# Last chunk of each stream in two halves, with rotary tables scaled once and loads, norms and result interleaved with neighbouring stages

## What was changed

- The stages of load and first layer norm become one. Chunks are transposed, copied, rounded and normed in turn.
- In self-attention, each batch's transposes of rows come after the scores of its first tile, and four chunks of the next norm's input are split inside the stage.
- The rotary tables are multiplied by the scales once for each layer and position, during self-attention, and stored in a tensor in device memory (`turns`). Both streams load the scaled tables, and the multiplication at every step is gone.
- The last chunk of each stream goes through the feed-forward as two halves of 256 columns, Z0 and Z1. Z0 is loaded and centred in the last steps of the loop, as soon as its two tiles are written; Z1 follows. The rounding and subtracting of normed values is on VectorE for both, and the low part of the next-to-last chunk's hidden values moves to GpSimd.
- The result stage is dissolved: chunks 0 to 3 are transposed and copied in the last steps of the second stream, 4 to 6 between the parts of its end, and the last in two halves.

The diff, cut to its core (renumbered semaphore counts, buffers and banks left out):

```diff
+        turns = nc.dram_tensor("turns", (128, 2, 4 * DH * NT), F32, kind="Internal").ap()
...
         def load_pe(e):
+            def turn(part):
+                for g in part:
+                    e.wait_ge((S.ld_x0, S.ld_x1, S.ld_x2, S.ld_x3)[g // 2], 16)
+                    e.wait_ge(S.in_x, g - 2 + 1)
+                    for j in range(4):
+                        mm = e.e.transpose(PS[:, g % 2, j * 128:(j + 1) * 128], B0.xtok[:, 4 * g + j, :], ident)
+                    mm.then_inc(S.in_tr, 1)
+
+            def norm(part):
+                layernorm_pe(e, 0, BM, lambda c: split_ready(e, c, 0), part, BESIDE)
+
             e.wait_ge(S.ld_cst, 16)
-            for g in range(8):
-                e.wait_ge((S.ld_x0, S.ld_x1, S.ld_x2, S.ld_x3)[g // 2], 16)
-                for j in range(4):
-                    mm = e.e.transpose(PS[:, g, j * 128:(j + 1) * 128], B0.xtok[:, 4 * g + j, :], ident)
-                mm.then_inc(S.in_tr, 1)
+            turn(range(4))
+            e.wait_ge(S.c_dve, 2)
+            norm(range(1))
+            turn(range(4, 6))
+            norm(range(1, 2))
+            turn(range(6, 8))
+            norm(range(2, NCH + 2))
             pe_end(e)
+
...
+        def load_act(e):
+            def norm(part):
+                layernorm_act(e, 0, BM, part, BESIDE)
+
+            def plain(c):
+                e.wait_ge(S.in_x, c + 1)
+                plain_act(e, x1, 0, (c,))
+
+            plain(0)
+            plain(2)
+            e.wait_ge(S.c_dve, 2)
+            norm(range(1))
+            plain(4)
+            norm(range(1, 2))
+            plain(6)
+            norm(range(2, NCH + 2))
+            act_end(e)
...
+        def load_pool(e):
+            plain_pool(e, x1, 0)
+            for c in range(NCH):
+                e.wait_ge(S.ln_hi, c + 1)
+                e.e.tensor_tensor(chunk(HL, c), chunk(yT, c), chunk(HH, c).bitcast(F32), ALU.subtract).then_inc(S.ln_lo, 1)
+            pool_end(e)
...
+            turned_x(range(2))
+            plain(1)
+            turned_x(range(2, 4))
+            plain(3)
+            turned_x(range(4, 8))
+            plain(5)
             e.wait_ge(S.ld_mk, 16)
-            for x in range(2):
-                e.e.tensor_copy(mk[:, x, :].rearrange("p (c k) -> p c k", k=128),
-                                B0.mkf[:, 128 * x:128 * x + 128].rearrange("p (o k) -> p o k", o=1).to_broadcast([128, 4, 128]))
-            e.e.tensor_copy(eye[:, :].rearrange("p (c k) -> p c k", k=64),
-                            B0.mkf[:, 256:320].rearrange("p (o k) -> p o k", o=1).to_broadcast([128, 8, 64]))
+            masks()
+            norm(range(1))
+            plain(7)
...
         def self_attention_sp(e, stage):
...
+            def load_turn(p):
+
+                e.wait_ge(S.tr_st, 16 * (p - 2 + 1))
+                e.wait_ge(S.tr_ld, 16 * p)
+                t = p % NT
+                e.e.dma_start(BR.tb[p % 2], a["c_rope"][:, 4 * DH * t:4 * DH * (t + 1)]).then_inc(S.tr_ld, 16)
+
+            def store_turn(p):
+                l, t = divmod(p, NT)
+                e.wait_ge(S.tr_sc, p + 1)
+                e.wait_ge(S.tr_st, 16 * p)
+                e.e.dma_start(turns[:, l, 4 * DH * t:4 * DH * (t + 1)], BR.tb[p % 2]).then_inc(S.tr_st, 16)
+
+            def layer_turns(l):
+
+                for p in range(NT * l, NT * l + NT):
+                    load_turn(p)
+                    if p > NT * l:
+                        store_turn(p - 1)
+                store_turn(NT * l + NT - 1)
+
             for l in range(2):
                 e.wait_ge(S.w_lo, l)
                 e.e.dma_start(BS.stage, a["L0_ffn_wqkv"][l]).then_inc(S.ld_attw, 16)
                 e.e.dma_start(wo[:, l, :, :], a["L0_ffn_wo"][l].rearrange("(c p) d -> p c d", p=128)).then_inc(S.ld_attw, 16)
+                if l == 0:
+                    layer_turns(0)
                 e.wait_ge(S.ld_attw, 32 * (l + 1))
...
+            layer_turns(1)
...
         def self_attention_pe(e, stage):
...
+            def rows(b):
+
                 for g in range(4):
                     e.wait_ge(S.sa_out, 4 * b)
                     for j in range(4):
                         t = 4 * g + j
                         mm = e.e.transpose(PS[:, 4 + g, j * 128:(j + 1) * 128], yT[:, b, t * 128:(t + 1) * 128], ident)
                     mm.then_inc(S.sa_tr, 1)
+
+            for b in range(NB):
                 for m in range(NT + 2):
+                    if m == 1:
+                        rows(b)
                     for h in range(2):
                         if m < NT:
...
+                if t == NT + 8:
+                    e.wait_ge(S.sa_out, 4)
+                    plain_act(e, x1, 1, (0, 2))
...
                                     PS[:, 4 + g, :]).then_inc(S.sa_tok, 1)
                 for m in range(NT):
...
         def self_attention_pool(e, stage):
...
+            def scale_turns(l):
+                for p in range(NT * l, NT * l + NT):
+                    tb = BR.tb[p % 2].rearrange("p (c x) -> p c x", c=2)
+                    e.wait_ge(S.tr_ld, 16 * (p + 1))
+                    e.e.tensor_tensor(tb, tb, qks[:, l, :, :].rearrange("p a b -> p (a b)")[:, None, :]
+                                      .to_broadcast([128, 2, 2 * DH]), ALU.mult).then_inc(S.tr_sc, 1)
+
+            e.wait_ge(S.ld_small, 16 * (len(small) + 2))
+            scale_turns(0)
             for l in range(2):
...
+            scale_turns(1)
...
+        NP = NC + 1
+
+        def cols(p):
+            return slice(0, CH) if p < NC - 1 else slice((p - NC + 1) * CH // 2, (p - NC + 2) * CH // 2)
+
+        def wide(p):
+            return slice(0, CH) if p < NC - 1 else slice(0, CH // 2)
+
+        def shifted_in(p):
+            return BL.ysf if p < NC - 1 else BL.ysl[:, cols(p)]
...
+            def shift_half(p):
+                h = p - NC + 1
+                n0 = 3 * CH + h * CH // 2
+                e.wait_ge(S.sl_lo, NC * u + NC)
+                e.wait_ge(S.la_out, hi(TS - 4 + 2 * h + 1) + 1)
+                e.e.dma_start(BL.ysl[0:64, cols(p)], yT[0:64, 1, n0:n0 + CH // 2]).then_inc(S.ys_f, 16)
+                e.e.dma_start(BL.ysl[64:128, cols(p)], yT[64:128, 1, n0 - 1:n0 + CH // 2 - 1]).then_inc(S.ys_f, 16)
...
             def tables(i):
-                t = i % NT
+                l, t = tile(i)[0], i % NT
                 if i >= 4:
                     e.wait_ge(S.la_rp, 2 * hi(i - 4) + 2)
                 e.wait_ge(S.tb_ld, 16 * hi(i))
-                e.e.dma_start(BL.tb[i % 4], a["c_rope"][:, 4 * DH * t:4 * DH * (t + 1)]).then_inc(S.tb_ld, 16)
+                e.e.dma_start(BL.tb[i % 4], turns[:, l, 4 * DH * t:4 * DH * (t + 1)]).then_inc(S.tb_ld, 16)
...
+                if chunk_at(s, 7) is not None and s < STEPS - 1:
                     shift_for_feed_forward(chunk_at(s, 7))
+                if s >= STEPS - 2:
+                    shift_half(NC - 1 + s - (STEPS - 2))
...
+            if u == 1:
+                od = out.rearrange("b (t p) d -> p (b t) d", p=128)
+                for g, (sem, n) in enumerate(((S.ou_ca, 1), (S.ou_cp, 1), (S.ou_ca, 2), (S.ou_cp, 2), (S.ou_cp, 3),
+                                              (S.ou_ca, 3), (S.ou_ca, 4))):
+                    e.wait_ge(sem, n)
+                    e.e.dma_start(od[:, 4 * g:4 * g + 4, :], BO.ob[g]).then_inc(S.s_out, 16)
+                e.wait_ge(S.ou_ca, 5)
+                e.e.dma_start(od[:, 28:30, :], BO.ob[7][:, 0:2, :]).then_inc(S.s_out, 16)
+                e.wait_ge(S.ou_cp, 4)
+                e.e.dma_start(od[:, 30:32, :], BO.ob[7][:, 2:4, :]).then_inc(S.s_out, 16)
+                e.wait_ge(S.s_out, 9 * 16)
...
                     centred(chunk_at(s, 9), 5)
+                if s == STEPS - 1:
+                    centred(NC - 1, 4)
...
+            def result(g, bank, tiles=range(4)):
+
+                for j in tiles:
+                    mm = e.e.transpose(PS[:, bank, j * 128:(j + 1) * 128], chunk(x1, g)[:, j * 128:(j + 1) * 128], ident)
+                mm.then_inc(S.ou_tr, 1)
...
-            A, B, Z = NC - 3, NC - 2, NC - 1
+                if s == STEPS - 2 and u == 1:
+                    e.wait_ge(S.la_mr, hi(TS - 1) + 1)
+                    for g in range(4):
+                        result(g, (2, 3, 0, 1)[g])
+                if s == STEPS - 1:
+                    if u == 1:
+                        e.wait_ge(S.ou_cp, 2)
+                    variance(NC - 1, 1)
+            A, B, Z0, Z1 = NC - 3, NC - 2, NC - 1, NC
             last = hi(TS - 1) + 1
             e.wait_ge(S.la_oe, last)
             e.wait_ge(S.la_ot, last)
             e.wait_ge(S.ff_ev, evicted(u, B, 1))
             second(A, 7)
             first(B, 2, 1, 6, S.ff_g)
+            if u == 1:
+                e.wait_ge(S.ou_cp, 1)
             first(B, 0, 0, 3, S.ff_l)
+            if u == 1:
+                e.wait_ge(S.ou_ca, 2)
             first(B, 1, 0, 2, S.ff_l)
+            e.wait_ge(S.la_out, last)
+            centred(Z1, 5)
```

(233 more changed lines are left out.)

222 lines of the change are left out of this document (109 added, 113 removed).

## What the kernel has to compute

```
x = x + attn_a(layernorm(x))    # softmax over axis 1 of x x^T, times x
x = x + ffn(layernorm(x))       # first stream
x = x + attn_b(layernorm(x))    # per-token weight from q, k statistics, times v, projected
x = x + ffn(layernorm(x))       # second stream, same weights

def ffn(x):                     # two layers, dim 128, 8 heads of 64
  for l in range(2):
    q, k, v = split(shift_token(x) @ wqkv[l])     # 128 -> 3 * 512
    q = l2norm(q) * q_scale[l]; k = l2norm(k) * k_scale[l]
    q = q*cos*scale + rotate_half(q)*sin*scale    # rotary tables of the position
    k = k*cos/scale + rotate_half(k)*sin/scale
    o = local_attention(q, k, v)                  # windows of 64 and the one before
    x = x + o @ wo[l]
    h = shift_token(x)
    h = (h - mean(h)) / sqrt(var(h) + 1e-5) * ln_g[l] + ln_b[l]
    a, g = split(h @ w1[l] + b1[l])               # 128 -> 2 * 341
    x = x + (a * gelu(g)) @ w2[l] + b2[l]
  return x
```

## Baseline

| what | before |
|---|---|
| median of 3 runs | 1646.56 us |
| profiled execution: its own time | 1647.32 us |
| profiled execution: span | 1645.4 us |
| TensorE matmul busy | 1447.4 us (88%) |
| ScalarE busy | 1290.6 us (78%) |
| VectorE busy | 1268.2 us (77%) |
| GpSimd busy | 1168.9 us (71%) |
| instructions | 46685 |

### Its profile

One profiled execution on the slowest core, in us unless ns is written; L12 is line 12 of the kernel. 1 busy time (PEld: TensorE's weight loads), 2 busy tenths in 40 slices (PEclk: granted clock), 3 DMA queues, 4 the chain that ended last, 5 costly groups with the idle time before them and its releaser, 6 DMA issues.

```text
span 1645.4 us, 46685 instructions
## 1 busy us (share of the span) xinstructions
PE 1447.4 (88%) x19015; PEld 1141.2 (69%) x19015; DVE 1268.2 (77%) x1688; ACT 1290.6 (78%) x1952; POOL 1168.9 (71%) x778
## 2 busy tenths in 40 slices
PE   5998987889999999999987667889999999999986
PEld 3777865767777777777764454767777777777764
DVE  6776657878888888888864857878888888888863
ACT  4876867688888888888875757788888888888874
POOL 3010016888999999999961647888999999999960
PEclk8999998999999999999998878999999999999998
DMA  3100003665656557565640003666566656565542
GB/s 94 52 7 3 0 7 76 129 117 118 118 117 120 115 122 120 114 115 120 117 76 7 1 7 81 134 114 121 115 119 117 119 119 116 114 116 122 111 76 58
DMA packets 350305, 149.09 MB, mean 91 GB/s; under 512 B 298306, under 2 KB 326028, under 8 KB 350092
## 3 DMA queue, kind: packets, MB, share of 16 engines
q1 hardware_dynamic: 350092, 146.11, 45.8%
HBM read 23.10 MB, written 2.10 MB: 15 GB/s over the span
## 4 chain that ended last, share of the span: by engine, by line
PE 33%; POOL 24%; ACT 17%; DVE 11%; issue 8%; DMA 5%; SPq 2%; DVEq 0%; POOLq 0%; ACTq 0%
POOL t L1247 10%; POOL t L1253 7%; PE PS L198 6%; PE PS L200 5%; PE PS L199 5%; DMA t<-t 4%; POOL HL L1271 3%; DVE t L1086 3%; ACT t L969 3%; ACT L1023 2%; ACT L969 2%; POOL HL L1266 2%; PE PS L695 2%; PE PS L399 2%; PE PS L401 2%
## 5 line engine op out<-in xcount | busy, mean ns | idle before, releaser
L1247 POOL TENSOR_TENSOR t<-t 128x1024 f32<-128x1024 f32 x128 | 438.3, 3424 | 100.3 <-DVE t L1086 99.0
L1253 POOL TENSOR_TENSOR t<-t 128x512 f32<-128x512 f32 x256 | 320.8, 1275 | 18.4
L1080 DVE TENSOR_REDUCE t<-t 128x16 f32<-128x1024 f32 x128 | 155.9, 1218 | 97.0 <-ACT t L883 96.9
L198 PE MATMUL PS<-wqh,HH 128*128 128x512 f32 x384 | 171.5, 447 | 34.9 <-DVE t L1086 20.0
L883 ACT ACTIVATE t<-PS 128x1024 f32<-128x1024 f32 x128 | 131.4, 1027 | 74.0 <-PE PS L200 73.7
L1086 DVE SCALAR_TENSOR_TENSOR t<-t,PS 128x1024 f32<-128x1024 f32 x128 | 155.2, 1212 | 20.1 <-ACT t L890 20.1
L1115 DVE TENSOR_REDUCE t<-PS 128x8 bf16<-128x1024 f32 x128 | 156.0, 1219 | 17.9 <-PE PS L669 17.6
L720 PE MATMUL PS<-t 128*64 128x65 f32 x4096 | 147.5, 224 | 23.6 <-DVE t L1146 22.2
L1096 DVE TENSOR_TENSOR t<-t 128x1024 f32<-128x1024 f32 x128 | 163.9, 1281 | 4.4
L896 ACT CAST t<-t 128x1024 bf16<-128x1024 f32 x128 | 133.3, 1041 | 35.9 <-POOL t L1253 33.7
L1103 DVE TENSOR_TENSOR t<-t,PS 128x1024 bf16<-128x1024 f32 x128 | 155.3, 1213 | 6.2 <-ACT PS L903 6.2
(11 more groups left out here) (250 smaller groups left out, 3685.0 us busy)
## 6 DMA issues: line engine op xcount, KB each, us to landing
t<-t SPq DMA_DIRECT2D x254, 130.0 KB, 2.5
t<-in_c_rope SPq DMA_DIRECT2D x128, 128.0 KB, 3.0
t<-yT SPq DMA_DIRECT2D x112, 128.0 KB
t<-t SPq DMA_TRANSPOSE x304, 3.3
t<-in_L_attn_a_x SPq DMA_DIRECT2D x4, 512.0 KB, 7.1
out_x<-t SPq DMA_DIRECT2D x8, 256.0 KB, 3.4
t<-yT SPq DMA_DIRECT2D x16, 127.8 KB
t<-in_L_ffn_wqkv SPq DMA_DIRECT2D x2, 768.0 KB, 4.4
```

What stands on the lines that cost most here:

```text
L198: e.matmul(o, ah, bh, start=not more, stop=False, skip_group_check=True)
L1080: e.e.tensor_reduce(ss[:, 0:16], BL.sq, AX.X, ALU.add).then_inc(S.la_ss, 1)
L1247: e.e.tensor_tensor(BL.tc.rearrange("p (x h) d -> p x h d", x=2), BL.qn.rearrange("p (x h) d -> p x h d", x=2), sin.to_broadcast([128, 2, ...
L1253: e.e.tensor_tensor(tv[:, :, 32 * s:32 * s + 32], tv[:, :, 32 * s:32 * s + 32], BL.tc[:, :, 32 * (1 - s):32 * (1 - s) + 32], ALU.add).then ...
```

## Forecast, written ahead of the run

The prediction took the streams as bound by a chain alternating between GpSimd and TensorE, and the rest by dependences between short instructions. Savings of 15 + 16 + 6.5 + 13 + 2 = 52.5 us gave 1594 us, range 1568 to 1620.

## On the chip

Faster: a run takes 2.6% less time than it did.

The changed kernel took 1605.11 us, median of 4 runs (1601.74 to 1611.12), the kernel before 1646.98 us over its 4 runs (1646.43 to 1651.26). The ratio is 0.9744, 95% interval 0.971 to 0.9779: faster by 2.6%. The profiled execution took 1603.7 us, with a span of 1601.9 us (1645.4 before).

What follows compares the result with a forecast made beforehand.

Steps and rivals of the forecast that it cites:

- The loops: In both streams: table multiplications leaving GpSimd's chain would give 44 us, counted as a third, 15 us, as TensorE and ScalarE limit.
- The ends of the streams: From the last tile's output to each stream's end, 27.4 us: halving the last chunk saves 8 us, twice, 16 us.
- The result: Result stage at the kernel's end, 10.6 us: about 4 us of transposes, copy and store remain, so 6.5 us less.
- The start: Start and self-attention: 6 us for folding border and norm, 7 for row transposes, 2 for splitting chunks inside self-attention.
- late weights that stall ScalarE: In self-attention: 32 small loads and stores delay the second layer's weights; nothing taken off in the likeliest case beyond rounding.
- The strongest way to the other side: Table round trips stall self-attention 40 us, streams gain nothing, ends give back about 30 us: about 1656 us.

## Review

### Why the prediction was right, and where it missed

The prediction gave 1594 us, with a range of 1568 to 1620. The kernel took 1605.11 us against 1646.98: 41.9 us less where 52.5 were forecast. The direction held and every part of the sum showed up, but the gain came out a fifth smaller.

**The main cause.** By the traces the largest part of the gain is that the last chunk of each stream goes through the feed-forward as two halves, the first beside the last tiles. From the last tile's output to the last addition of the feed-forward, 27.4 us in the first stream fell to 18.35 us. In the second stream 27.05 us fell to 18.34 us in a kernel whose result was kept in its own stage. With whole chunks put back in that kernel, the stretches around the two ends grew by 8.7 and 9.6 us, and the time went from 1613.03 to 1625.82 us. How much of this is the early start of the first half, and how much the shorter instructions, was not tried apart. Three further parts follow: the loops 12.6 us, the start 8.8, the result 3 to 6. These are differences of single traces, and the changed kernel's own runs spread over 9 us. In timed runs the start alone put back cost 16.9 us and the whole chunks 12.8, each give or take some 7 by their intervals, so those runs do not say which of the two is larger.

**The loops** (forecast 15 us: a third of the 44 us that the table multiplications on the chain of waits would give, since TensorE and ScalarE take over). Right in size and cause. The streams took 12.6 us less from first to last rotation, and with the multiplications alone put back they took 15.0 more; the period of four tiles went from 37.14 to 36.60 us and back to 37.15. GpSimd's share of the chain fell from 24 to 9% and ScalarE's rose from 17 to 24%. The 44 us were too much to begin with: they take two multiplications on the chain in each of 32 periods, and over the whole chain of the kernel before there are 40, not 64. At 0.7 us each that is an estimated 28 us, so nearly half came and not a third. Two runs tell why it is no more. With only four table loads in a stream, the loops fell by 3.1 us, which is within the scatter of traces. So the 31.7 us in which GpSimd waits for tables are mostly slack that it would otherwise spend waiting for VectorE. With squares for gelus and without ScalarE's table switches, the period fell only from 36.6 to 36.2 us and TensorE's share of the chain rose to 58%. The limits lie so close behind each other that 95 us of work taken off one engine gave 13 to 15.

**The ends of the streams** (forecast 8 us each). Right in kind and a little small: 9.1 and 8.7 us from the last output to the last addition.

**The result** (forecast 6.5 us: 10.6 us of border, transposes, copies and store down to about 4). The step counted what is taken away and nothing for where it goes. What is taken away is 7.6 us: after the last addition 3.2 us are left of 10.8. What is given back is 4.7 us in the changed kernel's trace, so that the stretch from the last rotation to the end was 57.5 us with the result alone put back and 54.6 with it moved, 2.9 us in all. But two stretches at half clock lie in those 54.6 us (from 1559.6 to 1563.0 and from 1590.3 to 1593.7 us). In a kernel with the same end, but with the table multiplications at every step, the clock stayed at 1.00 and the stretch took 51.3 us. There 1.4 us were given back and the net is 6.2 us, close to the forecast. So the price of the place is about 1.4 us, and the rest comes with the clock. Whether the 16 transposes in the last steps bring the clock down stays open.

**The start** (forecast 15 us: 6 for the border, 7 for the row transposes, 2 for splitting chunks early). This is the term that was mis-sized: 8.8 us came in the changed kernel's trace, 8.9 to 11.5 in those of the kernels with the same start and the tables. With the old start put back the three parts measured 3.9, 5.1 and 3.0 us, 12.05 in all: the border and the transposes were taken 2 us too high each, the splitting 1 too low. The rest is what I had priced at nothing, the 32 table multiplications in self-attention. They cost it at most 3.5 us with the old start (198.45 against 194.93 us) and 1.5 to 3.3 with the new one (191.56 and 193.38 us against 190.05 with the multiplications back in the streams); the 3.5 and the 3.3 each hold one stretch at half clock more on the longer side, the 1.5 does not. I had named the path, but not the mechanism. I feared late weights that stall ScalarE, but GpSimd's second subtraction of weights came only 0.7 us later. What happened is that the table multiplications hold up VectorE's short additions (0.15 to 0.70 us) and push GpSimd's first subtraction of weights from 66.6 to 83.8 us. Beside such a subtraction, of 3.5 us, a multiplication of VectorE takes 3.3 to 3.6 us instead of 0.28. It did so in the kernel before as well, but off the chain; at 84 us it is on it.

**The strongest way to the other side** (a stall of 40 us in self-attention and no gain in the streams) did not happen: self-attention was 1.5 us shorter than before (193.4 against 194.9 us), and the streams gained.

### What to carry to other kernels

When an engine shows 93% busy and stands on the chain twice a period, look at how idle the next ones are before pricing its relief: here TensorE was idle 12.5 of 200 us, and 95 us of removed work gave 13 to 15. A tail of dependent short steps is worth more than its busy time: halving its last chunk and starting the first half early gave 18 us in two places. Work that is moved beside other work has a price there, which the sum needs as a term of its own: the result moved for 7.6 us cost 1.4 in one trace and 4.7 in another, and the tables, moved for some 13 to 15, cost 1.5 to 3.3. And before a difference of 2 or 3 us between two traces is put down to an edit, compare the granted clock of both, stretch by stretch, and look at a third kernel with the same code there: here 3.2 us of matmuls at half clock were worth 1.5 us.

### What was not expected of the hardware

- VectorE's short instructions stretch to the end of the GpSimd instruction that runs beside them: 0.28 to 3.32 us, 0.15 to 0.70 us. The long one was there in the kernel before too (3.61 us at 70.97 us). GpSimd's own multiplication of 128x256 took 1058 ns on average in self-attention and 744 ns in the loop of the kernel before.
- At the very end TensorE's granted clock fell to 0.57 between 1590 and 1594 us in the changed kernel, behind a stretch of 5 us in which it was busy 3.10. In the kernel with the result apart it stayed at 1.00, behind a stretch in which it was busy 2.67 of 5 us. It also stayed at 1.00 from the last rotation to the last addition in the kernel with the multiplications back at every step, which has the same end as the changed one. So the same code was granted either clock there; what decides was not tried.
